# Two-layer graph kernel: float32 aggregation one group ahead, column sums and their transfer two groups ahead

**Trace summary.** How to read it: one execution, slowest core, us unless ns; L and a number is a source line. 1 busy time by engine, 2 the same in 40 slices (tenths; PEclk the granted TensorE clock), 3 DMA queues, 4 the chain that set the end, 5 groups by cost and what they waited for, 6 DMA issues and landing times.

```text
span 1235.5 us, 18163 instructions
## 1 busy us (share of the span) xinstructions
PE 1127.2 (91%) x7165; PEld 473.2 (38%) x7165; DVE 979.7 (79%) x556; ACT 906.3 (73%) x1176; POOL 22.6 (2%) x56
## 2 busy tenths in 40 slices
PE   2888888889989998999899999999999999989998
PEld 1433343334323433343344434444444344434443
DVE  6487888878977798779877987788878887677786
ACT  2677767777767777777777787777777777657864
POOL 2000000000000000000000000000000000000000
PEclk9999999999999999999999999999999999989999
DMA  8599988997998689778977797678767876439782
GB/s 340 183 349 337 328 322 317 353 345 266 341 353 327 225 330 366 284 256 291 356 277 271 270 345 262 253 285 299 269 250 258 323 265 257 181 146 366 262 289 86
DMA packets 44835, 354.67 MB, mean 287 GB/s; under 512 B 6672, under 2 KB 7696, under 8 KB 28368
## 3 DMA queue, kind: packets, MB, share of 16 engines
q10 hardware_dynamic: 28512, 298.86, 66.1%
q1 hardware_dynamic: 15040, 50.74, 11.0%
q0 software_dynamic: 1200, 3.93, 1.0%
HBM read 311.53 MB, written 40.89 MB: 285 GB/s over the span
## 4 chain that ended last, share of the span: by engine, by line
PE 62%; DMA 24%; ACT 6%; issue 4%; DVE 2%; SPq 1%; POOL 0%; ACTq 0%; DVEq 0%; POOLq 0%
PE l L495 22%; DMA mask<-before 13%; DMA adj<-adj_t 11%; PE rank L473 11%; PE part L511 7%; PE rank L668 5%; PE tot L458 5%; PE part L668 4%; ACT code L737 3%; PE part L473 2%; PE e L532 1%; ACT before L701 1%; SPq L316 1%; PE e L557 1%; DVE adj L1128 1%
## 5 line engine op out<-in xcount | busy, mean ns | idle before, releaser
L495 PE MATMUL l<-adj,h_all 128*64 128x512 f32 x2048 | 528.3, 595 | 0.7 <-ACT neigh_t L756 0.7
L998 DVE TENSOR_TENSOR deg_acc<-deg_acc,adj 128x4096 f32<-128x4096 f32 x117 | 517.0, 4418 | 0.0
L984 DVE TENSOR_SCALAR mask<-adj 128x3072 bf16<-128x3072 f32 x128 | 225.0, 1758 | 141.4 <-DMA adj<-adj_t 112.1
L473 PE MATMUL rank<-mask,here 128*64 128x512 bf16 x1272 | 246.5, 387 | 66.4 <-DMA mask<-before 48.5
L732 ACT ACTIVATE w_direct<-rank 128x512 int16<-128x512 f32 x324 | 187.4, 598 | 45.4 <-PE rank L473 39.5
L737 ACT ACTIVATE code<-rank 128x1024 uint8<-128x1024 f32 (+1 forms) x180 | 162.4, 908 | 49.3 <-PE rank L473 48.7
L473 PEld LDWEIGHTS rank<-mask,here 128*64 128x64 bf16 x1272 | 72.0, 109 | 276.9 <-DMA mask<-before 75.6
L495 PEld LDWEIGHTS l<-adj,h_all 128*64 128x64 f32 x2048 | 145.3, 137 | 77.6 <-issue 10.6
L710 ACT ACTIVATE mask<-adj 128x1024 bf16<-128x1024 f32 x128 | 135.3, 1057 | 42.7 <-issue 34.9
L511 PE MATMUL part<-w_direct,support 128*64 128x512 bf16 x864 | 129.4, 379 | 0.1
L701 ACT ACTIVATE before<-tot,before_bias 128x512 bf16<-128x512 f32 x128 | 87.7, 686 | 39.9 <-PE tot L458 38.5
(11 more groups left out here) (159 smaller groups left out, 818.9 us busy)
## 6 DMA issues: line engine op xcount, KB each, us to landing
adj<-adj_t ACTq DMA_DIRECT2D x124, 2048.0 KB, 8.8
codes<-code ACTq DMA_DIRECT2D x74, 512.0 KB, 7.6
adj<-codes SPq DMA_DIRECT2D x40, 512.0 KB, 5.2
adj<-adj_t SPq DMA_DIRECT2D x4, 2048.0 KB, 17.5
mask<-codes SPq DMA_DIRECT2D x16, 512.0 KB, 5.2
code<-codes SPq DMA_DIRECT2D x9, 512.0 KB, 5.1
deg_acc<-codes SPq DMA_DIRECT2D x9, 512.0 KB, 5.0
mask<-before SPq DMA_DIRECT2D x256, 4.0 KB
```

Of the source, the lines that this page charges most:

```text
L473: ins = nc.tensor.matmul(bank[rows, chunks[c]], matrix[:, rows], mask[:, n % RING, k, chunks[c]], start=True, stop=True, skip_group_check= ...
L495: ins = nc.tensor.matmul(l0_ps[halves[c], :], h_all[:, place(tau), :], adj[:, n % SLOTS, cols], start=tau == 0, stop=True, skip_group_chec ...
L984: nc.vector.tensor_scalar(mask[:, n % RING, 0:OWN_TILE, :].rearrange("p k i -> p (k i)"), adj[:, n % SLOTS, 0:OWN_TILE * STRIP], 0.0, None ...
L998: nc.vector.tensor_tensor(deg_acc[:], deg_acc[:], adj[:, n % SLOTS, :], ALU.add).then_inc(deg_added, 1)
```

**Starting point.**

- time, median of 3 runs: 1240.3 us (1237.09 to 1245.41)
- the profiled execution's own time: 1237.19 us, span 1235.5 us
- TensorE busy: 1127.2 us, 91% of the span
- VectorE, ScalarE busy: 979.7 us (79%), 906.3 us (73%)
- TensorE's granted clock: 0.994 of full, mean
- DMA moved: 354.67 MB, mean 287 GB/s
- the chain that ended last: TensorE 62%, DMA 24% (counts into the mask 13%, load of `adj` 11%), ScalarE 6%

**Computes.**

```python
# layer 0
h = relu(layernorm(x))
deg = sum(adj, axis=1)
x = x + concat([h, adj @ h / (deg + 1)]) @ W.T           # float32 aggregation
# layer 1
support = relu(layernorm(x)) @ weight
mask = adj != 0
rank = cumsum(mask, axis=1); deg = rank[:, -1:]
k = minimum(deg, 100); pos = rank - (deg - k)
w = mask * where(pos > 0, 0.5 ** (k - pos), 0)
x = x + w @ support + bias
```

**Change tried.**

- `l0` runs one group ahead of `rank`: `l0(n + 1, k)` stands beside `rank(n, k)`.
- `totals(n + 2)` follows the third tile of group n (the fourth in the first groups), where `totals(n + 1)` stood at the begin of group n; `fetch_before(n + 2)` and `put_before(n + 2)` move with it.
- `neigh_copy` and the end of layer 0 of a strip move up; VectorE does `row_sums` ahead of `degree`.
- Before the last stage VectorE decodes codes 0 and 1 ahead of the last `degree`, `end_agg` of the last strip is earlier, and VectorE and ScalarE share the first decodes in another way.
- The loads of `adj` are issued where they were, and slots and rings keep their sizes.

```diff
@@ -56,8 +56,8 @@
 ZERO_BIAS = 2.0 ** -86
 CODE_SLOTS = 9
-DVE_DECODES = (0, 1, 2, 3, 6, 7)
-ACT_DECODES = (4, 5)
+DVE_DECODES = (0, 1, 3, 5)
+ACT_DECODES = (2, 4)
 DIRECT_GROUPS = (0, 2, 4, 6, 8, 10, 12, 12)
...
@@ -335,10 +335,11 @@
                         sp.dma_start(support_v[F * c + row:F * c + row + TILES // 2, c, :], rows).then_inc(support_v_in, 16)
             put_before(0)
+            put_before(1)
             for n in range(total):
                 s, g = divmod(n, groups)
-                if n + 1 < total:
-                    put_before(n + 1)
+                if n + 2 < total:
+                    put_before(n + 2)
                 if s and g == SUPPORTS_AT:
                     first_supports(s - 1)
                 if n == 1:
...
@@ -591,35 +591,34 @@
                                            skip_group_check=True)
                 ins.then_inc(own_ps, 1)
-            end_at = {(0, 0): [end_agg], (2, 0): [end_h1t], (2, 2): [end_support], (2, 3): [end_own]}
+            end_at = {(0, 0): [end_agg], (1, 3): [end_h1t], (2, 1): [end_support], (2, 3): [end_own]}
             early_at = {(12, 1): [end_ht], (13, 1): [end_linear], (15, 2): [end_degree]}
             pe.wait_ge(consts, 1)
             nc.tensor.matmul(e0_ps[:, 0:1], here[:], below[:], start=True, stop=True).then_inc(rank_bias_ps, 1)
             totals(0)
-            l0(0, 0)
-            l0(0, 1)
+            for k in range(GROUP):
+                l0(0, k)
             for k in range(GROUP):
                 rank(0, k, 0)
                 rank(0, k, 1)
-                if k + 2 < GROUP:
-                    l0(0, k + 2)
+                l0(1, k)
                 if k == 1:
                     totals(1)
             pe.wait_ge(consts, 2)
+            totals(2)
             waiting = []
             for n in range(1, total):
                 s, g = divmod(n, groups)
-                totals_at = 2 if n < PE_SUMS else -1
-                if n + 1 < total and totals_at < 0:
-                    totals(n + 1)
+                totals_at = 3 if n < PE_SUMS else 2
                 for k in range(GROUP):
                     rank(n, k, 0)
-                    l0(n, k)
+                    if n + 1 < total:
+                        l0(n + 1, k)
                     rank(n, k, 1)
-                    if k == totals_at:
-                        totals(n + 1)
+                    if k == totals_at and n + 2 < total:
+                        totals(n + 2)
                     for t in waiting:
                         direct(t)
                     waiting = [GROUP * n + k] if is_direct(n) else []
...
@@ -628,6 +627,7 @@
                             part(s - 1)
                     for part in early_at.get((g, k), []):
                         part(s)
+            end_agg(strips - 1)
             for t in waiting:
                 direct(t)
...
@@ -635,7 +635,7 @@
             o_ps = [[rank_ps[:, 0:CHUNK], rank_ps[:, CHUNK:STRIP]], [part_ps[:, 0:CHUNK], part_ps[:, CHUNK:STRIP]]]
             e_last = strips - 1
-            end_late = {4: [end_h1t], 6: [end_support, end_own]}
+            end_late = {6: [end_h1t], 8: [end_support, end_own]}
             def merge_parts(s):
...
@@ -646,7 +646,6 @@
                 ins.then_inc(fin_ps, 1)
             pe.wait_ge(relu_done, relus(total - 1, GROUP - 1, 1))
-            end_agg(e_last)
             for m, (s, g) in enumerate(code_groups):
                 nth = m - code_start[s]
                 if nth == 0 and s == 1:
...
@@ -796,11 +795,11 @@
                 nc.scalar.activation(piece_st[:, 5, pieces[q][0]:pieces[q][1]], piece_st[:, 3, pieces[q][0]:pieces[q][1]],
                                      ACT.Abs_reciprocal_sqrt).then_inc(std_ready, 1)
-            end_at = {(0, 1): [partial_copy], (0, 2): [rank_v_copy], (1, 1): [x1_std], (2, 1): [h1t_copy],
-                      (2, 3): [support_hi], (3, 1): [support_lo, own_copy]}
+            end_at = {(0, 1): [partial_copy], (0, 2): [rank_v_copy], (1, 0): [x1_std], (2, 0): [h1t_copy],
+                      (2, 2): [support_hi], (3, 1): [support_lo, own_copy]}
             early_at = {(12, 3): [ht_copy]}
             squares_at = {(0, 3): 3, (2, 0): 4}
-            x_std_at = {(1, 3): 3, (2, 2): 4}
+            x_std_at = {(1, 2): 3, (2, 2): 4}
             piece_squares(0)
             piece_squares(1)
...
@@ -814,11 +813,9 @@
             piece_std(2)
             for n in range(total):
                 s, g = divmod(n, groups)
-                fetch_at = (2, 1) if 1 <= n < PE_SUMS else (1, 1) if n == 0 else (0, -1)
-                if g == 0 and s:
-                    neigh_copy(s - 1)
-                if n + 1 < total and fetch_at == (0, -1):
-                    fetch_before(n + 1)
+                fetch_at = (3, 1) if n < PE_SUMS else (2, 1)
+                if g == groups - 1:
+                    neigh_copy(s)
                 if not is_direct(n) and stored_index(n) >= RING:
                     m = stored_index(n)
...
@@ -835,8 +832,10 @@
                     relu(n, k, 1)
                     if k == 0 and n and not is_direct(n - 1):
                         store(n - 1)
-                    if (k, 1) == fetch_at:
-                        fetch_before(n + 1)
+                    if n == 0 and k == 1:
+                        fetch_before(1)
+                    if (k, 1) == fetch_at and n + 2 < total:
+                        fetch_before(n + 2)
                     if s == 0 and (n, k) in squares_at:
                         piece_squares(squares_at[n, k])
                     if s == 0 and (n, k) in x_std_at:
...
@@ -853,12 +852,11 @@
                 if n + SLOTS < total:
                     load(n + SLOTS)
             e_last = strips - 1
-            neigh_copy(e_last)
             partial_copy(e_last)
             rank_v_copy(e_last)
-            end_late = {4: [x1_std], 5: [h1t_copy], 8: [support_hi], 9: [support_lo, own_copy]}
+            end_late = {4: [x1_std], 7: [h1t_copy], 9: [support_hi], 10: [support_lo, own_copy]}
             def sums_out(s):
                 act.wait_ge(l1_done, products_done(stored_before[s + 1]))
...
@@ -1053,6 +1051,17 @@
                 dve.wait_ge(h1_ready, e + 1)
                 nc.vector.tensor_tensor(t_b[:], e1_ps[:].rearrange("p (t f) -> p t f", f=F), support[:, own(e), 0:F],
                                         ALU.subtract).then_inc(res_ready, 1)
+
+
+            def decode(m):
+                slot = m % CODE_SLOTS
+                dve.wait_ge(code_in[slot], 16 * (m // CODE_SLOTS + 1))
+                if m >= CODE_SLOTS:
+
+                    dve.wait_ge(l1_done, products_done(m - CODE_SLOTS) + 1)
+                cols = slice(0, DVE_SHARE if by_act[m] else GROUP * STRIP)
+                nc.vector.tensor_scalar(code_rooms[slot][1][:, cols], code_rooms[slot][0][:, cols], CODE_UNIT, None, ALU.mult
+                                        ).then_inc(dec_dve, 1)
             piece_centre(0)
...
@@ -1087,8 +1096,12 @@
                     h1_part(s - 1)
                 if g == groups - 1:
                     first_rows(s)
+                row_sums(n + 1)
+                if n == total - 1:
+                    decode(0)
+                    decode(1)
+                if g == groups - 1:
                     degree(s)
-                row_sums(n + 1)
                 if s and g == 2:
                     residue(s - 1)
                 if n == groups - 2:
...
@@ -1099,7 +1112,7 @@
             e_last = strips - 1
-            end_late = {3: x1_sum, 6: h1_part, 8: residue}
+            end_late = {1: x1_sum, 5: h1_part, 9: residue}
             def sums_out(s):
                 dve.wait_ge(l1_done, products_done(stored_before[s + 1]))
...
@@ -1118,15 +1131,8 @@
                                         x_all[:, own(s), :], ALU.add).then_inc(y_ready, 1)
             for m, (s, g) in enumerate(code_groups):
-                slot = m % CODE_SLOTS
-                if by_dve[m]:
-                    dve.wait_ge(code_in[slot], 16 * (m // CODE_SLOTS + 1))
-                    if m >= CODE_SLOTS:
-
-                        dve.wait_ge(l1_done, products_done(m - CODE_SLOTS) + 1)
-                    cols = slice(0, DVE_SHARE if by_act[m] else GROUP * STRIP)
-                    nc.vector.tensor_scalar(code_rooms[slot][1][:, cols], code_rooms[slot][0][:, cols], CODE_UNIT, None, ALU.mult
-                                            ).then_inc(dec_dve, 1)
+                if by_dve[m] and m > 1:
+                    decode(m)
                 if s == 0 and m in end_late:
                     end_late[m](e_last)
                 nth = m - code_start[s]
```

More of the change, by code:

```diff
@@ L391, in diagonal @@
                                              pattern=[[-1, t.shape[1]]], channel_multiplier=1))
[L394 to L397, removed]
             for matrix, unit in ((here, 1.0), (here_z, -1.0 / ZERO_VALUE)):
@@ L405, in _ @@
                 link(nc.gpsimd.memset(matrix[:, 0:1], 0.0))
```

(4 more changed lines are left out.)

**Estimate beforehand.** The prediction took TensorE to bound the strips, its ranks idling behind the counts' transfer. It took 31 us won in the strips plus 3 us for layer 0's end and first decodes: 1240.3 - 34 = 1206 us, range 1180 to 1234.

**Effect.** Run time went up by 2.3%.

The changed kernel took 1266.74 us (1264.98 to 1270.39) against 1239.2 us of the kernel before (median of four runs): ratio 1.0227, 95% interval 1.0197 to 1.0257. It is slower by 2.3%, where 1206 us was forecast.

What follows compares the result with a forecast made beforehand.

Steps and rivals of the forecast that it cites:

- the pricing of the removed wait: In the strips, of the 48.5 us that TensorE's ranks waited for the counts' transfer, 31 us were kept as time won.
- bandwidth that limits the gain: In the early strips: DMA engines already busy 0.89 of the time, VectorE waiting 112.1 us for `adj`; not all comes back.
- The wait for the transfer: TensorE's ranks idle behind the transfer of a group's counts, 48.5 us, most of it expected to leave the path.
- The end: Earlier end of layer 0 and earlier first decodes, forecast to win 3 us.
- The way to the other side that was named: Early strips: TensorE waits at `totals` for the mask, 1.5 us in some 45 stored groups, 68 us; 1260 us; slower 0.06.

**Why the prediction was wrong.**

**The main cause.** The kernel became slower because the change put the column sums and the counts ahead of ScalarE's issue of the next load. In the stored groups the time is set by a loop through the loads: a load lands, ScalarE makes a mask from it and goes through the rest of its group, and at the group's end it issues the load of two groups later. Two groups therefore take the time of a load, from its issue to the start of ScalarE's mask, and of the stretch from there to the next issue. In the 38 stored groups in the middle of the strips these were 10.10 and 5.13 us on average before, (10.10 + 5.13) / 2 = 7.61 us a group, where 7.58 us were measured. After the change they were 10.12 and 6.21 us, 8.17 us a group, where 8.21 us were measured: the load is the same, the stretch is longer. The change put the column sums (0.86 us of TensorE, which the ranks of the fourth tile wait for) and the counts into that stretch, where they had stood behind the issue, mostly in time that ScalarE spent waiting for a landing anyway (in 10 of 42 stored groups the counts still held up ScalarE's mask, in nine of them by at most 0.5 us). By the median the stretch grew from 4.98 to 5.84 us, and half of the additional 0.86 us falls on each group: an estimate of 28 us in the 66 stored groups in the middle and at the begins of the strips, which lost 32.3 us. With only the sums, counts and transfer put back the kernel took 1238.07 us (ratio 1.0000, interval 0.9975 to 1.0025); with only these moved in the kernel before it took 1274.93 us (1.0272, 1.0231 to 1.0313). With the load issued ahead of the counts, and nothing else of the change undone, it took 1224.21 us (0.9866, 0.9843 to 0.9890).

That ScalarE's order is enough for this fits two rules of the Trainium skill. "TensorE: Matmul & The Clock Gate" says in its section "Architectural detail: the array is 16× 32×32, not 1× 128×128" that ScalarE and VectorE take their instructions strictly in order, and "DMA: Bandwidth & Descriptors" says in its section "Anatomy of one DMA — SWDGE (gpsimd) path" that a DMA's semaphore waits are held by the engine that issues it, not by the DMA engines (the section is on transfers issued by GpSimd; this note in it speaks of the DMA engines in general, and the loads here are issued by ScalarE). The traces agree: moving the issue up in ScalarE's order, from the end of its group to behind the third tile's ranks, with the same load and the same slots, was worth 42.5 us.

**The step that failed** is the pricing of the removed wait: the prediction kept 31 of the 48.5 us that the ranks waited for the counts as time won, and of the loads it said only that they "are issued where they were", so that the sums would want the mask a quarter of a group sooner. The issue stayed in its place in the program, but what ScalarE has to get through ahead of it grew, so it came later: 5.84 us after the start of ScalarE's mask instead of 4.98 us. In place of the 31 us won the stored groups lost 32.3 us. The rows held a sign of it: VectorE waited 112.1 us for loads of `adj`, more than the ranks waited for the counts, while the DMA engines moved 317 GB/s between 40 and 170 us, a rate that other slices of the same page exceed (353, 366 GB/s). The prediction read this as bandwidth that limits the gain, and didn't follow the load back to what issues it. That there was room shows in a run of the changed kernel with the load issued at the head of ScalarE's group: it moved 329 GB/s in the same stretch, with one slice at 400 GB/s.

**What was right.** The wait for the transfer did leave: TensorE's ranks waited 44.0 us for it between 40 and 1060 us before and 9.1 us after. It wasn't worth that time, because the stored groups went by the loop through the loads, and the change made that loop longer; the ranks' idle time went from 66.4 to 71.8 us, now behind ScalarE's codes, which were waiting for the landing. The end was worth more than the 3 us forecast, 6.9 us from the last mask to the end.

**The way to the other side that was named**, TensorE standing at the sums until the mask is made, came near in time (1260 us), but by luck: that wait rose from 3.2 to 17.2 us, not to the 68 us it was priced at, and it isn't what cost the time. With the load's issue moved up it was 17.9 us, and the kernel took 1224.21 us. Nor was it load-bound groups that had it: 12.5 us of the 17.2 us lie in seven waits, at the mask of the fourth group of seven strips, where VectorE came straight from its row sums, without waiting for a load.

**What stays open.** TensorE's granted clock fell to 0.96 to 0.97 between 40 and 690 us, from 0.99 to 1.00. In the 42 stored groups from the fifth of a strip on, the mean of the stretch from landing to load rose by 1.05 us (5.26 to 6.31 us), the median by 0.86 us; if all of the difference is the clock, it is half of 0.19 us in each of 66 groups, some 6 us, an estimate. No run held the clock up by itself. With the load at the head of the group the mean clock was as low, 0.981 for 0.982, and the kernel took 1238.45 us, 28 us less than the changed kernel, so the low clock stood beside the faster time as well.

**What to carry to other kernels.**

Where loads are issued by a compute engine, follow the loop from a landing to the next issue on that engine: where that loop sets the pace, whatever is put between them lengthens every pass, however idle the engines are on average, and what stands behind the issue is free as long as the engine would wait anyway. A wait that the chain names is worth its time only if the loop that runs beside it is shorter; write down the length of both loops before pricing the removal of one. When work is moved ahead so that a buffer comes free sooner, move the load that fills it as well: here that turned a loss of 2.3% into a gain of 1.3%.

**What the runs showed of the hardware.**

TensorE's granted clock fell from 0.99 to 1.00 between 40 and 690 us to 0.96 to 0.97; from 690 us on it was 0.99 to 1.00 in both kernels. In the changed kernel's chain at 260.98 us eight matmuls of the column sums took 1.71 us where they take 0.86 us elsewhere, the lower of the two levels, 1.2 GHz; ahead of them the ranks had stood 2.85 us for ScalarE's code, and ScalarE 2.36 us for a load:

```profile
246.36 10.41 DMA adj<-adj_t
257.23 0.57 issue
257.81 1.01 ACT code L736
259.27 1.28 PE l L495 x4
260.98 1.71 PE tot L458 x8
```

Six groups' sums in the strips ran at this rate in the changed kernel, none in the kernel before. With the load issued ahead of the counts, where the ranks waited 18.3 us for ScalarE's codes instead of 52.9 us, the mean granted clock was 0.991 again, for 0.982 in the changed kernel. It need not be a load that is waited for: with the load at the head of the group the ranks waited 47.6 us for the codes, the mean clock was 0.981, and at 302.89 us the eight matmuls took 1.71 us after the ranks had stood 3.98 us for a code, and ScalarE 4.29 us for VectorE's row sums.
